# A two-layer graph network: the first six quads of layer 0 from raw rows of x instead of rows of table B

## The diff under test

The first six quads of layer 0 (24 tiles) no longer gather rows of table B. GpSimd gathers the raw rows of x for them, with indices of their own loaded first, while table B is made. VectorE takes the statistics of these rows, VectorE and ScalarE normalise them, TensorE transposes them, and VectorE and ScalarE copy them back with the ReLU. In those quads a second product with the source weights is accumulated into z in PSUM, and `add_z` becomes a copy. The ring serves the quads from the sixth on. GpSimd's set-up goes to others: index ramp and identity to VectorE, the negated gate columns, the edge weights (VectorE's before) and the zeroing of `acc` to ScalarE, the maximum over partitions to TensorE and VectorE.

```diff
@@ -55,6 +55,9 @@
 LOG_EXP = "natural_log_exp_and_others"
+SQUARE_ROOT = "sqrt_and_others"
+R = 6
+RAW = R * TQ
 NG = -(-CH // 4)
...
@@ -192,6 +203,8 @@
         turn_bank = [ps_s[0], ps_s[1], ps_t]
+        half_z = ps_z[1].rearrange("p (h t) z -> p h (t z)", h=2)
+        raw_bank = [ps_t[:], ps_n[:], half_z[:, 0], half_z[:, 1]]
         bank = [ps_z[i][:, 2 * j:2 * j + 2, :].rearrange("p t z -> p (t z)") for i in range(2) for j in range(2)]
...
@@ -297,13 +318,27 @@
         IDX_LOADS, W_LOADS = 3 * 16, 4 * 16
-        IOTAS = 5 + SINGLE + 2
+        IOTAS = 2 + SINGLE + 2
+        BY_ACT = (2, 4)
+        BACK_BY_ACT = (1, 3, 5)
         ACT_GROUPS = 3
         DVE_GROUPS = NG - ACT_GROUPS
+        def slot(m):
+            return (m - R) % SL
         def gathered(m):
-            return 16 * sum(tiles(q) for q in range(m % SL, m + 1, SL))
+            return 16 * sum(tiles(q) for q in range(R + slot(m), m + 1, SL))
+        def raw_tiles(q):
+            return range(q * TQ, (q + 1) * TQ)
+        def raw_flat(q):
+            return raw[:, q * TQ:(q + 1) * TQ, :].rearrange("p t f -> p (t f)")
         def loads(m, each=1):
...
@@ -351,6 +386,7 @@
         def _(sp):
+            sp.dma_start(raw_i[:], src_first).then_inc(raw_i_in, 16)
             for g in range(NG):
...
@@ -466,45 +502,38 @@
         def _(pool):
-            nc.gpsimd.memset(ident[:], 0.0).then_inc(iota_ready, 1)
-            nc.gpsimd.iota(iota_i[:], pattern=[[1, P]], base=0, channel_multiplier=0).then_inc(iota_ready, 1)
-            nc.gpsimd.iota(part_i[:], pattern=[[0, 1]], base=0, channel_multiplier=1).then_inc(iota_ready, 1)
             nc.gpsimd.memset(ones_bf[:], 1.0).then_inc(iota_ready, 1)
             nc.gpsimd.memset(ones_row[:], 1.0).then_inc(iota_ready, 1)
             starts = [0] + [GQ * (q + 1) for q in DUE] + [GQ * (QUADS - 2), GROUPS]
             for k in range(SINGLE + 2):
                 passed = k if k <= SINGLE else SINGLE + 2
                 nc.gpsimd.memset(complete[:, starts[k]:starts[k + 1]], float(P * passed)).then_inc(iota_ready, 1)
-            pool.wait_ge(iota_ready, IOTAS)
-            nc.gpsimd.affine_select(out=ident[:], in_=ident[:], compare_op=ALU.not_equal, fill=1.0, base=0,
-                                    pattern=[[-1, P]], channel_multiplier=1).then_inc(ident_ready, 1)
-            pool.wait_ge(w_in, W_LOADS)
-            for k, gate_columns in enumerate((w_node[:, :, :, 0, :], w_edge[W:P, :, 0, :], bias[:, :, 0, :])):
-                nc.gpsimd.tensor_scalar(gate_columns, gate_columns, -1.0, None, ALU.mult).then_inc(w_ready, 1)
-                pool.wait_ge(w_ready, k + 1)
-            pool.wait_ge(worst_ready, 1)
-            nc.gpsimd.partition_all_reduce(worst_all[:], worst[:], P, RMAX).then_inc(worst_spread, 1)
-            nc.gpsimd.memset(acc[:], 0.0).then_inc(acc_zero, 1)
+            pool.wait_ge(raw_i_in, 16)
+            for q in range(R):
+                for t in raw_tiles(q):
+                    nc.gpsimd.indirect_dma_start(
+                        raw[:, t, :], None, x,
+                        bass.IndirectOffsetOnAxis(ap=raw_i[:, t:t + 1], axis=0)).then_inc(raw_in[q], 16)
             pool.wait_ge(idx_in, IDX_LOADS)
             def layer(l, sorted_edges):
                 def fast():
-                    for n in range(QUADS):
+                    for n in range(0 if l else R, QUADS):
                         m = n + l * QUADS
-                        if n == 0 and l == 0:
+                        if n == R and l == 0:
                             pool.wait_ge(b_out, 16 * len(STORES))
-                        elif n == 0:
+                        elif l == 1 and n == 0:
                             for i in range(NS):
                                 pool.wait_ge(staged_out[i], 32 * len(range(i, SINGLE, NS)))
                             pool.wait_ge(rest_b_out, 32)
-                        if m >= SL:
+                        if m >= SL + R:
                             pool.wait_ge(z_ready, m - SL + 1)
                         for k in range(tiles(m)):
                             t = n * TQ + k
                             nc.gpsimd.indirect_dma_start(
-                                gath(m % SL)[:, k, :], None, b_tables[l],
-                                bass.IndirectOffsetOnAxis(ap=src_i[:, t:t + 1], axis=0)).then_inc(gath_in[m % SL], 16)
+                                gath(slot(m))[:, k, :], None, b_tables[l],
+                                bass.IndirectOffsetOnAxis(ap=src_i[:, t:t + 1], axis=0)).then_inc(gath_in[slot(m)], 16)
                 def general():
...
@@ -575,8 +604,13 @@
             pe.wait_ge(iota_ready, IOTAS)
-            for c in range(2 * CH):
-                s, c = (1, c) if c < CH else (0, c - CH)
+            for i in range(2 * CH):
+                if i == CH // 2:
+                    copied_out(4)
+                    pe.wait_ge(worst_ready, 1)
+                    nc.tensor.matmul(ps_s[1][0:1, 0:P], worst[:], ident[:],
+                                     start=True, stop=True).then_inc(worst_spread, 1)
+                s, c = (1, i) if i < CH else (0, i - CH)
                 copied_out(c // 4)
...
@@ -587,6 +621,18 @@
             pe.wait_ge(a_rows, CH)
+            def turn_raw(q):
+                if q >= len(raw_bank):
+                    pe.wait_ge(raw_back[q - len(raw_bank)], 1)
+                pe.wait_ge(raw_normed[q], TQ)
+                for k, t in enumerate(raw_tiles(q)):
+                    tr = nc.tensor.transpose(raw_bank[q % len(raw_bank)][:, k * P:(k + 1) * P], raw[:, t, :], ident[:])
+                tr.then_inc(raw_turned, 1)
+            for q in range(R):
+                turn_raw(q)
             def product(k):
...
@@ -618,9 +664,19 @@
                         pe.wait_ge(z_ready, m - 1)
+                    from_raw = l == 0 and n < R
+                    if from_raw:
+                        pe.wait_ge(raw_back[n], 1)
+                        if n == 1:
+                            pe.wait_ge(raw_back[2], 1)
+                            pe.wait_ge(raw_back[3], 1)
                     for k in range(tiles(m)):
                         mm = nc.tensor.matmul(ps_z[m % 2][:, k, :], left[:, m % ES, k * P:(k + 1) * P],
-                                              right[:, m % ES, k // TG, :], start=True, stop=True)
+                                              right[:, m % ES, k // TG, :], start=True, stop=not from_raw)
+                        if from_raw:
+                            mm = nc.tensor.matmul(ps_z[m % 2][:, k, :], raw[:, n * TQ + k, :],
+                                                  w_node[:, 0, 1].rearrange("p j f -> p (j f)"),
+                                                  start=False, stop=True)
                     mm.then_inc(z_mm, 1)
...
@@ -733,6 +789,7 @@
         def _(act):
+            act.preload_act_table_set(SQUARE_ROOT)
             act.wait_ge(var_ready, 1)
...
@@ -744,6 +801,9 @@
                 a.then_inc(h_ready_act, 1)
+            act.wait_ge(w_in, W_LOADS)
+            for gate_columns in (w_node[:, :, :, 0, :], w_edge[W:P, :, 0, :], bias[:, :, 0, :]):
+                nc.scalar.activation(gate_columns, gate_columns, ACT.Copy, scale=-1.0).then_inc(w_ready, 1)
             for g in range(DVE_GROUPS, NG):
...
@@ -753,6 +813,26 @@
                         .then_inc(b_rows, 1)
+            act.wait_ge(w_ready, 3)
+            for j in range(ES):
+                mv = nc.scalar.copy(right[W:P, j], w_edge[W:P, 0].rearrange("p j f -> p (j f)").unsqueeze(1)
+                                    .to_broadcast((FE, GQ, Z)))
+            mv.then_inc(right_ready, 1)
+            act.wait_ge(ident_ready, 1)
+            nc.scalar.copy(acc[:].rearrange("p s n -> p (s n)"), zero[:].to_broadcast((P, 2 * NP)))\
+                .then_inc(acc_zero, 1)
+            act.preload_act_table_set(SQUARE_ROOT)
+            act.wait_ge(raw_var_ready, 1)
+            nc.scalar.activation(raw_rstd[:], raw_var[:], ACT.Sqrt).then_inc(raw_root, 1)
+            act.preload_act_table_set(LOG_EXP)
+            act.wait_ge(raw_shift_ready, 1)
+            for q in BY_ACT:
+                for t in raw_tiles(q):
+                    nc.scalar.activation(raw[:, t, :], raw[:, t, :], ACT.Relu, bias=raw_shift[:, t:t + 1],
+                                         scale=raw_rstd[:, t:t + 1]).then_inc(raw_normed[q], 1)
+            for q in BACK_BY_ACT:
+                act.wait_ge(raw_turned, q + 1)
+                nc.scalar.activation(raw_flat(q), raw_bank[q % len(raw_bank)], ACT.Relu).then_inc(raw_back[q], 1)
             def next_copy(k):
...
@@ -848,6 +928,17 @@
                 dve.wait_ge(prep, done[0])
+            nc.vector.memset(zero[:], 0.0)
+            link(nc.vector.memset(iota_f[:, 0:1], 0.0))
+            for i in range(7):
+                link(nc.vector.tensor_scalar(iota_f[:, 2 ** i:2 ** (i + 1)], iota_f[:, 0:2 ** i], float(2 ** i),
+                                             None, ALU.add))
```

(96 more changed lines are left out.)

## What the kernel has to compute

```python
h = relu(layernorm(x))                                    # no affine part, eps 1e-5
def cgconv(x, src, dst, e, Wf, bf, Ws, bs, gamma, beta, rmean, rvar):
    z = concatenate([x[dst], x[src], e], axis=-1)         # 128 + 128 + 64 columns
    msg = sigmoid(z @ Wf + bf) * softplus(z @ Ws + bs)
    summed = segment_sum(msg, dst, n); cnt = segment_sum(1, dst, n)
    out = summed / maximum(cnt, 1)
    return (out - rmean) * rsqrt(rvar + 1e-5) * gamma + beta + x
return x + cgconv(cgconv(h, ...layer 0), ...layer 1)
```

## The kernel as it stood

| what | before |
|---|---|
| time, median of 3 runs | 1051.16 us (1050.14 to 1051.92) |
| the profiled execution's own time | 1051.47 us |
| its span | 1049.7 us |
| busy: TensorE, VectorE, ScalarE, GpSimd | 797.4, 861.7, 583.6, 754.3 us |
| indirect DMAs issued by GpSimd | 782, 0.95 us busy each |
| granted TensorE clock over the span | 0.86 |

### Profiler output for the unedited kernel

How to read it: one execution, slowest core, us unless ns; L and a number is a source line. 1 busy time by engine, 2 the same in 40 slices (tenths; PEclk the granted TensorE clock), 3 DMA queues, 4 the chain that set the end, 5 groups by cost and what they waited for, 6 DMA issues and landing times. The chain is left out here.

```text
span 1049.7 us, 17742 instructions
## 1 busy us (share of the span) xinstructions
PE 797.4 (76%) x3844; PEld 626.2 (60%) x3844; DVE 861.7 (82%) x1867; ACT 583.6 (56%) x873; POOL 754.3 (72%) x821
## 2 busy tenths in 40 slices
PE   4687778877788878788858777777777777776776
PEld 3566656766566556566636655556556556565665
DVE  7679888888888889879976788778878888887876
ACT  4257555555565565547625555555555555555654
POOL 2677777777777777777727777777777777777773
PEclk9889887689889899889987788887888887898886
DMA  5967666676667677767736666666666666666662
GB/s 157 311 194 207 193 182 185 187 202 195 190 192 202 190 209 203 197 181 211 221 116 186 191 185 181 188 187 181 189 184 194 183 191 186 193 187 180 197 192 72
DMA packets 121843, 198.62 MB, mean 189 GB/s; under 512 B 26705, under 2 KB 71302, under 8 KB 121734
## 3 DMA queue, kind: packets, MB, share of 16 engines
q0 software_dynamic: 37536, 102.55, 35.9%
q1 hardware_dynamic: 68758, 69.59, 22.4%
q10 hardware_dynamic: 15440, 25.31, 7.8%
HBM read 182.63 MB, written 14.71 MB: 188 GB/s over the span
## 5 line engine op out<-in xcount | busy, mean ns | idle before, releaser
L622 PE MATMUL ps_z<-right,left 128*128 128x256 f32 x1564 | 477.0, 459 | 46.5 <-DVE hot L1036 24.5
L505 POOL DMA_INDIRECT work<-b_table,src_i x398 | 377.0, 947 | 130.4 <-issue 118.2
L505 POOL DMA_INDIRECT gath_high<-b_table,src_i x384 | 363.3, 946 | 117.0 <-issue 116.7
L784 ACT ACTIVATE work<-work 128x1024 f32<-128x1024 f32 x196 | 206.7, 1055 | 417.4 <-DVE work L977 411.7
L622 PEld LDWEIGHTS ps_z<-right,left 128*128 128x128 f32 x1564 | 339.8, 228 | 120.9 <-DVE hot L1036 38.1
L645 PE MATMUL ps_s<-hot,msg 128*128 128x64 f32 x1564 | 246.2, 302 | 184.7 <-DVE msg L998 184.5
L645 PEld LDWEIGHTS ps_s<-hot,msg 128*128 128x128 f32 x1564 | 226.4, 213 | 258.4 <-DVE msg L998 254.3
L977 DVE TENSOR_TENSOR work<-ps_z,work 128x1024 f32<-128x1024 f32 x100 | 121.3, 1213 | 70.0 <-issue 47.2
L1026 DVE SCALAR_TENSOR_TENSOR left<-dst_b,target,ps_s 64x256 f32<-64x256 int32 x392 | 168.0, 465 | 0.1
L977 DVE TENSOR_TENSOR work<-ps_z,gath_high 128x1024 f32<-128x1024 f32 x96 | 117.1, 1220 | 61.5 <-issue 52.9
L986 DVE SCALAR_TENSOR_TENSOR ps_t<-ps_t,work 128x512 f32<-128x512 f32 x196 | 135.9, 693 | 10.1 <-issue 3.4
(11 more groups left out here) (92 smaller groups left out, 251.1 us busy)
## 6 DMA issues: line engine op xcount, KB each, us to landing
left<-in_edge_t SPq DMA_DIRECT2D x196, 128.0 KB
right<-a_table SPq DMA_DIRECT2D x392, 64.0 KB
dst_b<-in_dst_row ACTq DMA_DIRECT2D x193, 128.0 KB
work<-b_table,src_i POOLq DMA_INDIRECT x398
gath_high<-b_table,src_i POOLq DMA_INDIRECT x384
b_table<-stage SPq DMA_DIRECT2D x21, 128.0 KB, 3.2
a_table<-stage SPq DMA_DIRECT2D x21, 128.0 KB, 3.3
b_table<-work SPq DMA_DIRECT2D x4, 640.0 KB, 3.4
```

The lines of the kernel that those rows point to most:

```text
L505: nc.gpsimd.indirect_dma_start(gath(m % SL)[:, k, :], None, b_tables[l], bass.IndirectOffsetOnAxis(ap=src_i[:, t:t + 1], axis=0)).then_inc ...
L622: mm = nc.tensor.matmul(ps_z[m % 2][:, k, :], left[:, m % ES, k * P:(k + 1) * P], right[:, m % ES, k // TG, :], start=True, stop=True)
L784: nc.scalar.activation(lnz[:, h, 0:t], z[:, h, 0:t], ACT.Exp).then_inc(exp_ready, 1)
```

## Timing with the edit

Change in run time: -2.4%.

| what | before | after |
|---|---|---|
| time, median | 1050.88 us (1050.14 to 1051.92, 4 runs) | 1025.66 us (1023.3 to 1026.36, 4 runs) |
| ratio, 95% interval | | 0.9755 (0.9737 to 0.9774) |
| span of the profiled execution | 1049.7 us | 1024.5 us |
| busy: TensorE, VectorE, ScalarE, GpSimd | 797.4, 861.7, 583.6, 754.3 us | 786.8, 863.5, 600.0, 745.0 us |

The account below looks back on a forecast made before the run. It took GpSimd's gathers to pace layer 0: 24 x 1.25 = 30 us out, against a heavier opening for the consumers. With ends near 501 us (gathers) and 510 us (VectorE), layer 0 ends some 24 us earlier: 1027 us, 1020 to 1037 us.

Parts of the forecast that it names:

- GpSimd sets the pace at 1.25 us a tile, so 24 tiles are worth 30 us: Layer 0: a gather takes 0.947 us plus 0.30 us of issue; 24 gathers leave the chain, 30 us.
- Table B ready near 38 us: Layer 0's opening: gathers from B start near 38 us and alone allow the end near 501 us.
- The first sum of z at 64 us in place of 57.9, for VectorE's work on the raw rows: Layer 0's opening: VectorE gets 5.6 us of statistics and 4.8 us of normalisations, some standing before the first z.
- The raw quads at about 5.3 us each until 95 us, from products of 2.8 us a quad, twice: Layer 0's first six quads: each needs twice 8.32/3 = 2.8 us of products, about 5.3 us a quad.
- VectorE done near 510 us, so that both ends lie close together: Layer 0's end: VectorE would finish near 510 us, gathers alone near 501 us; end taken some 24 us earlier.
- 92 quads at 4.1 us and 38 us for the node parts: Layer 0 after the raw quads: VectorE's remaining quads and later node parts (an estimate) end near 510 us.
- its two ends, 501 and 510 us: Layer 0's end: near 501 us by gathers alone started near 38 us, near 510 us by VectorE.
- The way to the slower side, a full ring and VectorE at 4.75 us a quad: Layer 0 from 95 us: late start fills the ring, layer 0 ends near 532 us, kernel 1053 us; slower 0.03.

## Looking back

### Why the prediction was right, and which steps were off

The main cause: in layer 0 GpSimd's gathers from table B set the end, and the change takes 24 of 391 out of that chain and issues them while B is being made. A table of every kernel, from the first gather from B to the last sum of z in layer 0, shows it:

| kernel | tiles gathered from B | first gather, us | last sum, us | between, less 1.25 us a tile |
|---|---|---|---|---|
| before | 391 | 36.91 | 529.95 | 4.3 |
| set-up moved, no raw quads | 391 | 38.59 | 533.62 | 6.3 |
| the change, six raw quads | 367 | 41.29 | 505.24 | 5.2 |
| four raw quads | 375 | 39.63 | 514.43 | 6.1 |
| four raw quads, issued after the weights | 375 | 37.84 | 510.62 | 4.0 |
| six raw quads gathered, not processed | 367 | 40.19 | 504.40 | 5.5 |
| six raw quads, set-up back on GpSimd | 367 | 61.30 | 524.98 | 4.9 |

In all seven kernels, with different work for the consumers in the first quads, the stretch is the tiles at 1.25 us and 4 to 6 us of tail. For the change: 24 x 1.25 = 30.0 us less, 4.4 us of later start, 0.9 us more tail, so 24.7 us; the time fell by 25.2 us, from 1050.88 to 1025.66 us.

- **GpSimd sets the pace at 1.25 us a tile, so 24 tiles are worth 30 us: right.** A gather took 0.947 us and 0.30 us of issue on both sides, and with four raw quads in place of six the ratio to before was 0.9833 and not 0.9755: 8.2 us, for 10.0 us of gathers that started 1.7 us sooner.
- **Table B ready near 38 us: off by 3 us.** The first gather from B came at 41.3 us, 4.4 us later than before. In the making of B the first product started 2.0 us later, ScalarE's copies took 0.9 us longer, and 1.5 us more went between the last copy and the first gather. The 2.0 us belong to the raw gathers: VectorE used the last small load at 14.58 us in place of 12.28, and with four raw quads the same load came 1.4 us sooner when the raw gathers were held back until it had landed, and B 1.8 us sooner. Their size is known to about 1 us only: with the same six early raw quads gathered but not processed, that load was used at 13.51 us. The Trainium skill, in DMA: Bandwidth & Descriptors, section "Issuing engines are not separate DMA queues", says that DMAs of all issuing engines run on the same 16 engines and interleave; this shift agrees. The other two belong to the moved set-up: without any raw quad they are there as well (1.0 and 1.5 us), the first product came 0.7 us earlier than before, and B in all 1.7 us later. What in the moved set-up makes the last store of B land later stays open.
- **The first sum of z at 64 us in place of 57.9, for VectorE's work on the raw rows: right in the number** (63.45 us), **half right in the reason.** Of the 5.5 us, 2.6 are a later start of the first product for z (56.75 against 54.14 us), with VectorE still at its work; 2.9 are the second products of the first quad, which ran at a granted clock near 0.5. With the raw rows gathered but not processed the first product came only 0.3 us earlier (56.49 us), as it then waited for rows of table A.
- **The raw quads at about 5.3 us each until 95 us, from products of 2.8 us a quad, twice: too slow.** They took 4.1 us each on average (63.45 to 88.09 us for six). The price of 2.8 us came from matmuls that ran mostly at a granted clock of 0.50 (1.2 GHz), behind 10.66 us in which TensorE had waited; the next quad of the same kernel took 1.99 us at 1.00. After the change the clock was back at 1.00 by 63 us, both products of a quad took 3.5 us and with the sums of messages 4.5 us, and TensorE, busy for all of the 20 us from 60 to 80 us, set the pace.
- **VectorE done near 510 us, so that both ends lie close together: wrong.** VectorE caught up with the gathers at 279.6 us, first waited there for one, and waited 18.5 us in all; without these waits it would have been done near 487 us (an estimate: 505.24 less 18.5). The raw quads were done 7 us before the 95 us forecast, and what was put behind them, 92 quads at 4.1 us and 38 us for the node parts, 415 us, came to 399 us (505.24 - 88.09 - 18.5). With the raw rows gathered but not processed the kernel ran at 0.9747 of before, against 0.9755: the statistics, transposes and second products cost the end nothing measurable. By gathers alone from 41.3 us, 367 x 1.25 + 4.3 us give 504.4 us, and 505.24 us were measured. That 1027 us came so close is in part luck: of its two ends, 501 and 510 us, the later one would have set the time, about 1031 us, but it put the end 24 us earlier, between the two; B assumed too early and VectorE assumed too slow erred to its two sides.
- **The way to the slower side, a full ring and VectorE at 4.75 us a quad: it did not come.** VectorE took 4.0 us a quad up to 180 us, and GpSimd's seven waits for a slot were at most 0.3 us each.
- **The set-up's part was not priced.** Moved alone it lost 0.26% (1056.42 against 1053.46 us); with the raw quads kept and the set-up back on GpSimd, 1046.9 against 1052.8 us was left of the gain, since B's gathers then began at 61.3 us. It pays nothing itself, but it empties the time into which the raw gathers go.

### What to carry to other kernels

When one engine's issue sets a stage, ask what of its list can be issued while it waits for the stage to open, even if other engines have to do more work for it; the worth is the count times the price of one, less what the early transfers cost the loads that open the stage. A price read from a row holds for the clock of that row: here eight matmuls took 2.8 us mostly at 0.50 and 1.99 us at 1.00. Clear the engine's early time first: here either half of the change alone was worth little. A ring in front of consumers that are faster than the producer hides both a late start and extra work in the first pieces, as long as it does not fill for long.

### What the runs showed of the hardware that was not expected

A gather of 128 rows took GpSimd 0.952 us at 512 bytes a row and 0.947 us at 1024.

GpSimd's first `iota` waited 7.64 us for nothing that the profile shows (started at 8.60 us); with the set-up moved, GpSimd had no such gap.

In the kernel before, VectorE's first copy of the edge weights started 0.34 us after GpSimd's zeroing of `acc`, and lasted 5.43 us, to 0.27 us behind its end; the next two copies took 0.41 and 0.42 us. With the set-up back on GpSimd and the copies 23 us behind the zeroing, each took 0.42 us. First the kernel before (start and length of the zeroing, then the copies, ns min/median/max, first and last start), then that one (the whole run, mean ns):

```profile
25.09 5.50 POOL L487 MEMSET acc<- 128x6400 f32 x1
...
L913 DVE COPY right<-w_edge x3: 409/418/5434, 25.4 to 31.1; 64x512 f32<-64x512 f32 x3
```

```profile
L992 DVE COPY right<-w_edge 64x512 f32<-64x512 f32 x6 | 2.2, 422 | 0.0
```

The Trainium skill, in SBUF — State Buffer, section "SBUF: two separate sides", says that VectorE in some modes and GpSimd share a pair of ports under an exclusive lock, which whichever starts first holds for its whole instruction; these rows agree with it.
